# Cross-attention on one core: the mask moved from the scores to the probabilities, and a new order of TensorE's work in each round

**Trace summary.** One profiled execution on the slowest core, in us unless ns is written; L12 is line 12 of the kernel. 1 busy time (PEld: TensorE's weight loads), 2 busy tenths in 40 slices (PEclk: granted clock), 3 DMA queues, 4 the chain that ended last, 5 costly groups with the idle time before them and its releaser, 6 DMA issues. The chain is left out here.

```text
span 1423.2 us, 53389 instructions
## 1 busy us (share of the span) xinstructions
PE 1291.4 (91%) x23132; PEld 898.1 (63%) x23132; DVE 811.5 (57%) x2118; ACT 487.7 (34%) x716; POOL 396.2 (28%) x838
## 2 busy tenths in 40 slices
PE   5576749999999999999999999999998799999997
PEld 2344435777777777777777777777777644545443
DVE  1577745666666666666667666676665212232323
ACT  2133321444444444444444444444443322121210
POOL 0645432211311222221231222113111044343433
PEclk9777775999999999999999999999998899999999
DMA  7300001334343343343344334344344000000000
GB/s 222 101 0 0 0 0 42 98 105 122 113 120 112 113 129 93 125 125 101 116 120 119 103 123 121 96 129 120 105 140 84 2 1 0 1 14 1 13 0 27
DMA packets 72124, 112.41 MB, mean 79 GB/s; under 512 B 8828, under 2 KB 62332, under 8 KB 71932
## 3 DMA queue, kind: packets, MB, share of 16 engines
q1 hardware_dynamic: 71932, 109.39, 25.9%
HBM read 107.55 MB, written 1.84 MB: 77 GB/s over the span
## 5 line engine op out<-in xcount | busy, mean ns | idle before, releaser
L803 DVE TENSOR_REDUCE mx<-ps 112x1 f32<-112x500 f32 (+1 forms) x768 | 489.4, 652 | 202.6 <-PE ps L686 200.9
L686 PE MATMUL ps<-ctxT,qbd 32*112 32x500 f32 x1536 | 581.7, 635 | 20.4 <-POOL ctx_ones L645 8.3
L909 ACT ACTIVATE probsT<-ps 125x896 f32<-125x896 f32 x384 | 352.2, 917 | 470.5 <-PE ps L731 465.0
L715 PE MATMUL ps<-qbd,ctxT 32*125 32x112 f32 x6144 | 435.9, 281 | 0.5 <-issue 0.5
L715 PEld LDWEIGHTS ps<-qbd,ctxT 32*125 32x125 f32 x6144 | 377.1, 187 | 3.0 <-issue 1.4
L686 PEld LDWEIGHTS ps<-ctxT,qbd 32*112 32x112 f32 x1536 | 185.6, 175 | 159.6 <-DVE mx L803 85.1
L746 PE MATMUL ps<-probsT,ctx_ones 125*32 125x56 f32 x12288 | 207.4, 216 | 3.1 <-issue 2.9
L746 PEld LDWEIGHTS ps<-probsT,ctx_ones 125*32 125x32 f32 x12288 | 168.6, 111 | 31.9 <-issue 4.4
L731 PE MATMUL ps<-mT,sel 32*125 32x448 f32 x768 | 179.1, 462 | 1.1 <-DVE ps L824 0.7
L1343 DVE TENSOR_TENSOR gated<-silu,ps 128x448 f32<-128x448 f32 x48 | 29.7, 618 | 181.0 <-ACT silu L1249 181.0
L602 POOL TENSOR_TENSOR nm_split<-nm,unit 112x4 fp32r<-112x4 f32 x64 | 13.3, 207 | 399.3 <-DVE nm L814 397.9
(11 more groups left out here) (132 smaller groups left out, 1133.3 us busy)
## 6 DMA issues: line engine op xcount, KB each, us to landing
ctxT<-in_ctxT SPq DMA_DIRECT2D x64, 750.0 KB, 7.0
ctxN<-in_ctx SPq DMA_DIRECT2D x32, 1500.0 KB
xT<-in_xT SPq DMA_DIRECT2D x1, 1792.0 KB, 9.2
X<-in_x SPq DMA_DIRECT2D x2, 896.0 KB
out<-out_rows SPq DMA_DIRECT2D x32, 56.0 KB
w<-in_w13T SPq DMA_DIRECT2D x1, 1536.0 KB, 8.0
b<-in_b13T SPq DMA_DIRECT2D x8, 96.0 KB, 8.0
w<-in_w2T SPq DMA_DIRECT2D x1, 768.0 KB, 9.6
```

The source lines that it names most:

```text
L686: nc.tensor.matmul(ps[0:PR, bank, 0:UN], qbd[rows, npar, k, :, :].rearrange("p h n -> p (h n)"), cT[rows, npar, k, u * UN:(u + 1) * UN], s ...
L715: last = nc.tensor.matmul(ps[0:KT, 2 * (h % 2) + j, t * PR:(t + 1) * PR], cT[rows, par, k, at:at + KT], qbd[rows, par, k, :, :].rearrange( ...
L803: nc.vector.reduce_max(mx[:, p, u:u + 1], ps[0:PR, bank, 0:free], AX.X).then_inc(s_mx, 1)
L909: nc.scalar.activation(pT[:, h % 4, :, :], ps[0:KT, bank:bank + 2, 0:RG * PR], ACT.Exp).then_inc(s_ex, 1)
```

**Timings so far.**

| | before |
|---|---|
| median of three runs | 1419.98 us |
| the profiled execution's own time | 1425.01 us |
| its span | 1423.2 us |
| TensorE products, busy | 1291.4 us, 91% |
| TensorE weight loads, busy | 898.1 us, 63% |
| VectorE, busy | 811.5 us, 57% |
| ScalarE, busy | 487.7 us, 34% |
| GpSimd, busy | 396.2 us, 28% |
| from 400 to 600 us: TensorE / weight loads / VectorE / ScalarE | 195.91 / 149.00 / 137.47 / 85.19 us |
| granted clock of TensorE, 400 to 600 us | 1.00 |

**Reference program.**

```python
# q: [32, 56, 256] (after the first layer norm), k = v = ctx_2048: [32, 1500, 256], 16 heads of 16
scores = jnp.einsum('bhqd,bhkd->bhqk', qh, kh) / math.sqrt(hd)
qi = jnp.arange(Sq)[:, None] + (Sk - Sq)
ki = jnp.arange(Sk)[None, :]
causal = ki <= qi
scores = jnp.where(causal[None, None], scores, -10000.0)
attn = jax.nn.softmax(scores, axis=-1)
out = jnp.einsum('bhqk,bhkd->bhqd', attn, vh)
...
x = _layernorm(x + _L0_xattn_ref(x, ctx_2048, ctx_2048), axis=-1)
```

**Change tried.** The mask is now applied to the exponentials in SBUF. In the first two rounds of each three, a small extra product puts the maximum's share plus -10000 into 56 spare columns of each score bank; the exponential covers them too, and VectorE copies them over the masked probabilities three rounds later. The shift stands right behind the scores; one set of value products, four rounds back, follows it in every round. The first of the key score tiles goes between the two maxima units. The turned maximum goes to spare columns of the output bank, as a product in the rounded type, at the end of rounds 5 and 11. The probabilities have six buffers instead of four.

```diff
-MU = (4, HR - 2)
+MU = (5, HR - 1)
+LAG = 4
...
-            if h in MU:
-                units.append((par, h, "m"))
...
-        pT = sb("probsT", [KT, 4, 2, RG * PR])
+        pT = sb("probsT", [KT, 6, 2, RG * PR + T])
...
+        MC = 2 * PG * T
+        EC = RG * PR
...
+                for c, part in ((2, -8192.0), (3, MASKED + 8192.0)):
+                    nc.gpsimd.memset(nh[:].bitcast(F32).rearrange("p (r c) -> p r c", c=32)[:, :, c:c + 1],
+                                     part).then_inc(s_k, 1)
...
-                def turn_max(i, par, h, first=False, begun=0):
-
-                    bank = bank_free(i, (par, h, "m"), first, begun)
+                def turn_max(i, par, h):
+
                     pe.wait_ge(s_lo, i * 4 + par * 2 + MU.index(h) + 2)
-                    nc.tensor.transpose(ps[:, bank, 0:PR], nh[:].bitcast(F32), cst[0:PR, 0:PR]).then_inc(s_mp, 1)
+                    nc.tensor.matmul(ps[:, O, MC:MC + PR], nh[:], one[:], start=(i == -1), stop=True,
+                                     skip_group_check=True).then_inc(s_mp, 1)
...
                 def shift(i, par, h):
...
-                    if g == NU - 1:
-                        pe.wait_ge(s_tm, i * 8 + par * 4 + h // NU + 1)
                     for j in range(PG):
                         rows = slice(32 * (PG * rr + j), 32 * (PG * rr + j) + 32)
+                        if g < 2:
+
+                            nc.tensor.matmul(ps[0:KT, 2 * (h % 2) + j, EC:EC + T], sel_low[rows, :],
+                                             mT[rows, k, g * T:(g + 1) * T], start=False, stop=True,
+                                             skip_group_check=True)
                         nc.tensor.matmul(ps[0:KT, 2 * (h % 2) + j, 0:RG * PR], sel[rows, :],
                                          mT[rows, k:k + 1, :].to_broadcast([32, RG, PR]), start=False, stop=True,
                                          skip_group_check=True).then_inc(s_ma, 1)
...
                 def values(i, par, h):
...
                     pe.wait_ge(s_ex, i * 2 * HR + par * HR + h + 1)
+                    if g == NU - 1:
+                        pe.wait_ge(s_tm, i * 8 + par * 4 + h // NU + 1)
+                    if h + LAG in (MU[0] + 1, HR) and (i, par, h) != (NB, 1, HR - LAG):
+
+                        pe.wait_ge(s_mT, i * 4 + par * 2 + (h + LAG) // (2 * NU) + 1)
...
-                            if h in MU and not (last_body and par == 1 and h == MU[1]):
-                                turn_max(i, par, h, first)
                             if (par, h) == (0, FIN) and not first:
                                 finish(i - 1, bank_free(i, (0, FIN, "f")))
-                            if not (last_body and par == 1 and h >= LEAD):
-                                for j in range(PG):
-                                    maxima_scores(i, par, h, j, first)
-                            if par == 0 and h == 0:
-                                if first:
-                                    pe.wait_ge(s_sel, 2)
-                            keys(i, par, h)
-                            for back in ((3,), (), (4, 3))[h % NU]:
-                                if h >= back:
-                                    values(i, par, h - back)
-                                elif not (first and par == 0):
-                                    values(i - 1 + par, 1 - par, HR + h - back)
+                            scored = not (last_body and par == 1 and h >= LEAD)
+                            if scored:
+                                maxima_scores(i, par, h, 0, first)
+                            keys(i, par, h, range(1))
+                            if scored:
+                                maxima_scores(i, par, h, 1, first)
+                            keys(i, par, h, range(1, 4))
                             shift(i, par, h)
+                            if h >= LAG:
+                                values(i, par, h - LAG)
+                            elif not (first and par == 0):
+                                values(i - 1 + par, 1 - par, HR + h - LAG)
+                            if h in MU and not (last_body and par == 1 and h == MU[1]):
+                                turn_max(i, par, h)
...
                 def mask(i, par, h):
 
-                    dve.wait_ge(s_st, i * 16 + par * 8 + h // NU * 2 + 2)
+                    dve.wait_ge(s_ex, i * 2 * HR + par * HR + h + 1)
...
                     nc.vector.memset(seen[:], 0.0)
-                    bank = 2 * (h % 2)
-                    o = ps[64:KT, bank:bank + 2, 3 * PR:4 * PR]
                     lo, hi = CONST["last_keys"]
-                    nc.vector.copy_predicated(
-                        o, cst[64:KT, lo:hi].bitcast(I32).unsqueeze(1).to_broadcast([KT - 64, 2, PR]),
-                        fill[64:KT].unsqueeze(1).to_broadcast([KT - 64, 2, PR])).then_inc(s_tm, 1)
+                    for p in range(2):
+                        last = nc.vector.copy_predicated(
+                            pT[64:KT, h % 6, :, (RG - 1) * PR + p * T:(RG - 1) * PR + (p + 1) * T],
+                            cst[64:KT, lo:lo + T].bitcast(I32).unsqueeze(1).to_broadcast([KT - 64, 2, T]),
+                            pT[64:KT, (h - 2 + p) % 6, :, EC:EC + T])
+                    last.then_inc(s_tm, 1)
...
-                                    mask(i, par, h)
+                                    if h >= NU:
+                                        mask(i, par, h - NU)
+                                    elif not (first and par == 0):
+                                        mask(i - 1 + par, 1 - par, HR + h - NU)
...
                 def exponentials(i, par, h):
...
-                        act.wait_ge(s_pv, i * 2 * HR + par * HR + h - 3)
+                        act.wait_ge(s_pv, i * 2 * HR + par * HR + h - 5)
+                        if g == 0:
+                            act.wait_ge(s_tm, i * 8 + par * 4 + h // NU - 1)
                     bank = 2 * (h % 2)
-                    nc.scalar.activation(pT[:, h % 4, :, :], ps[0:KT, bank:bank + 2, 0:RG * PR],
+                    cols = EC + T if g < 2 else EC
+                    nc.scalar.activation(pT[:, h % 6, :, 0:cols], ps[0:KT, bank:bank + 2, 0:cols],
                                          ACT.Exp).then_inc(s_ex, 1)
...
                         for h in range(HR):
+                            if h == LAG and not (first and par == 0):
+                                evacuate(i - 1 + par, 1 - par)
+                            exponentials(i, par, h)
                             if h in MU and not (last_body and par == 1 and h == MU[1]):
                                 place_max(i, par, h)
-                            if h == 2 and not (first and par == 0):
-                                evacuate(i - 1 + par, 1 - par)
-                            exponentials(i, par, h)
```

More of the change, by code:

```diff
@@ L46 @@
 for _name, _width in (("ident", P), ("head", HB), ("head2", 2), ("causal", T), ("tail", TAIL), ("last_keys", PR),
-                      ("row_start", 1), ("sel", 1), ("cos", D), ("sin", D), ("pick0", P), ("pick_step", P),
+                      ("row_start", 1), ("sel", 1), ("sel_low", 1), ("cos", D), ("sin", D), ("pick0", P), ("pick_step", P),
                       ("pick1", P), ("weight_rows", 2), ("iota", E), ("grp", CG)):
@@ L73, in constants @@
     put("sel", (row[:, None] % 32 < 2).astype(np.float32))
+    put("sel_low", (row[:, None] % 32 < 4).astype(np.float32))
     half = DH // 2
@@ L542, in cross_attention @@
         sel = sb("sel32", [P, KT], F32R)
-        fill = sb("fill", [P, 1])
+        sel_low = sb("sel_masked", [P, KT], F32R)
+        one = sb("ident_rounded", [PR, PR], F32R)
         seen = sb("seen", [P, 1])
@@ L558, in cross_attention @@
         s_mp, s_mT = sem("m_turned"), sem("mT_ready")
-        s_st, s_tm, s_ma, s_ex = sem("last_keys_scored"), sem("last_keys_masked"), sem("shifted"), sem("exp_ready")
+        s_tm, s_ma, s_ex = sem("last_keys_masked"), sem("shifted"), sem("exp_ready")
         s_pv, s_aT, s_at = sem("attended"), sem("aT_ready"), sem("attended_turned")
@@ L587, in _ @@
                 pool.wait_ge(s_k, 3)
+                for c, part in ((2, -8192.0), (3, MASKED + 8192.0)):
+                    nc.gpsimd.memset(nh[:].bitcast(F32).rearrange("p (r c) -> p r c", c=32)[:, :, c:c + 1],
+                                     part).then_inc(s_k, 1)
+                pool.wait_ge(s_k, 5)
                 nat = cN[:].rearrange("p (a t h d) -> p a t h d", a=2, t=NT, d=DH)
@@ L666, in bank_free @@
                     par, h, kind = UNITS[m]
-                    if kind == "m":
-                        pe.wait_ge(s_mT, (i - back) * 4 + par * 2 + MU.index(h) + 2)
-                    elif kind == "f":
+                    if kind == "f":
                         pe.wait_ge(s_y0, i - back)
@@ L703, in finish, with keys @@
                     last.then_inc(s_at, 1)
-                def keys(i, par, h):
+                def keys(i, par, h, tiles):
```

(67 more changed lines are left out.)

**Effect.** New time over old: 0.9476, so faster.

The kernel after takes 1343.95 us (median; 1341.31 to 1347.95), against 1420.99 us before; the ratio is 0.9476, 95% interval 0.9453 to 0.9498. That is 77 us less. The forecast was 1325 us, 1270 to 1380.

The account below looks back on a forecast made before the run. It took the loop through three banks to bind, with neither engine full. A pass summed 38.4 + 1.5 + 2.4 + 4.8 to 47 us, saving 7, or 112 in sixteen; about 95 taken off gave 1325 us, range 1270 to 1380.

Parts of the forecast that it names:

- the loop through the three banks of maxima scores: Cross-attention: neither TensorE nor VectorE is full; this loop binds; maxima-score loads idle 101.6 us of 600, VectorE waits 124.6.
- one set of value products in every round: Cross-attention rounds: evening out the value products addresses stops worst around rounds without them, 0.76 us at the second unit.
- the mask's move out of the path: Cross-attention: takes the mask (0.46 us) from in front of the shift; it still costs VectorE about as much, later.
- The size of a plain round, 1.60 us: Cross-attention: a round with one set of values needs about 1.60 us; 24 of them make 38.4 us a pass.
- 4.8 and 1.5: Per pass: 8 masked rounds with VectorE behind by about 0.6 us, 4.8 us; turning and finishing, about 1.5 us.
- 17 for stops that stay: Whole kernel: some stops will stay, so about 95 us is taken off instead of the 112 us of sixteen passes.
- The small shift products: TensorE, two of three rounds: a new small matmul pair, allowed 0.15 us, 2.4 us a pass.
- The way to the slower side: Cross-attention: VectorE's maxima still pace the ring; small shifts' loads and changes cost about 0.1 us a round: 1450 us; slower 0.10.

**Why the forecast held in its size and failed in its cause.**

**That the loop through the three banks of maxima scores, and not a full engine, held the kernel back: right.** With nothing changed but the turned maximum put back into a slot of that ring, the kernel after lost 21 us of its 77. The idle time of the maxima scores' loads fell from 101.6 to 50.3 us in 600 with the whole change, and a pass over two batches from 53.97 to 49.55 us.

**That one set of value products in every round would remove those stops, as the chief gain: wrong.** With one set in every round as its only change the kernel before took 1418.1 us beside 1420.4, and with the uneven spread put back the kernel after took 1344.8 us beside 1344.0. There the spread did away with half of the waits for a bank (99 to 46.5 us in 600), but VectorE still stood 0.83 us for the key scores ahead of its mask, and the shift (the product that adds the negated maximum), no longer covered by two sets of values, now waited 31.7 us for the mask. In the kernel after, the spread saves 29.4 us of waits for VectorE in 600 us and costs 25.5 us of new idle time between shift and values.

**The main cause is how the turned maximum is handled.** Twice a batch TensorE turns the maxima. The kernel before did it ahead of a round's scores and through a slot of the ring of three banks; the kernel after does it at the end of the next round, into spare columns of another bank. A pass has 24 rounds, eight groups of three, and four of the groups turn a maximum. From before to after, the four that turn one fell from 29.1 to 25.0 us a pass, and the four others from 25.7 to 25.0: 4.1 of the 4.8 us gained in a full pass lie where a maximum is turned. Taking the turned maximum out of the ring and to its later place, in the rounded type, together with a key tile between the two units, six buffers and values four rounds back, took the time from 1418.1 to 1377.1 us, 41 us of 77, and all of it lies in the four groups that turn one (28.9 to 26.0 us; the others stayed at 25.7). The slot in the ring alone, put back in the kernel after, costs 21 us (1364.7): a round that holds a turned maximum, the second of its pass, took 2.82 us from shift to shift instead of 2.17. The later place is the likely second part, since the waits for a bank right ahead of the turning, 13.1 us in 600 with the even spread alone, are gone even where the slot is kept; no run had it alone. How the 41 us divide beyond that stays open.

**The key tile between the two units** was in the change and had no term in the forecast. With both units ahead of the key scores the kernel after takes 1359.9 us, 16 us more; behind a masked round the first key scores then load 0.35 us after the first unit and not beside it, and such a round took 2.26 us instead of 2.03. In the step from 1418.1 to 1377.1 us the tile brought nothing that the groups without a turned maximum show.

**That the mask's move out of the path would help: right, and mis-sized by being left out of the sum.** With the values ahead of the shift, the kernel took 1377.1 us with the mask on the scores and 1360.8 us with it on the probabilities: 16 us net of the small products. The mask on the scores costs more than its own 0.46 us: with the even spread alone VectorE stopped 0.83 us ahead of it, which put off that round's maxima and through them the next round's second unit (0.28 us), and the shift waited too (0.31 us). How the 16 us divide between these was not measured.

**The shift's new place ahead of the values had no term in the forecast, and is worth 17 us.** With the values ahead of the shift (and the output's evacuation one round earlier) the kernel took 1360.8 us. What that order costs is seen in part only: stops inside a set of values of 11.5 us in 600 instead of 6.3.

**The size of a plain round, 1.60 us, was too small.** It was read from the load of the second of a round's two score units, at 651.89 us behind a stop of 0.23 us, to the next round's first product. The round's own first unit (loads at 651.28 us), and the shift ahead of it, had gone before and ran under that stop. From shift to shift the same round took 2.30 us:

```profile
651.18 0.18 PEld L731 LDWEIGHTS ps<-mT,sel 32*125 32x125 f32 x2
...
653.48 0.18 PEld L731 LDWEIGHTS ps<-mT,sel 32*125 32x125 f32 x2
```

Back to back, from shift to shift, the kernel after needs 1.81 us, and 1.92 us with the small products. Sixteen times 1.92 and eight times 1.81 are 45.2 us, where the forecast had 24 x 1.60 + 2.4 = 40.8. The remaining 4.8 us of a full pass (49.96 us) are the eight rounds behind a masked one, turning included, with 3.8, and the finishing with 0.9. The forecast had 4.8 and 1.5 for these, 6.3, and no row behind either. So one error took off part of the other. The forecast's pass was still too short, 47 us where a full one takes 50. It took 7 us off each of sixteen passes, 112 us, and held back 17 for stops that stay. Measured, fourteen full passes gained 4.7 us each, the short last one nothing, and the stretch ahead of them 12.1 us, part of it clock. With the chief cause wrong and two sizes wrong in opposite directions, it is luck in good part that the time came within 19 us.

**The small shift products: taken as 0.15 us a round, measured 0.11.** The price was right in kind: each has its own load, 0.11 us ahead of the full shift's (1.92 us from shift to shift with them, 1.81 without).

**The way to the slower side** (bank stops unchanged, loads of the small shifts and changes between row groups and full height on top, 1450 us) had its second half: 0.21 us of idle loads behind every shift appeared. But with the values ahead of the shift that idle time was gone and a round still took about 1.8 us.

On that gap, the Trainium skill, TensorEngine Tiling (Array Packing), Key Properties, states that "Changing tiling mode (not just tile) drains the TensorE". The trace agrees in that the 0.21 us appear where full-height values follow the row-tiled shift, and shows also that they do not appear behind the short key products (no idle time ahead of the value loads at 659.21 us in the kernel with the values ahead of the shift). The Trainium skill, TensorE: Matmul & The Clock Gate, The mechanism, says that weight loads overlap running products only where the row groups differ; the trace agrees in part. In that same kernel the next round's key loads, where they are on other rows, began 0.01 us after the shift's loads (659.75 and 659.74 us). Where they are on the shift's own rows they began 0.11 us after them, at 658.05 us, and there too the shift's products still ran, by the profile from 657.97 to 658.42 us, with the ends of products modelled.

**What to carry to other kernels.**

A round's length is to be read from one point of it to the same point of the next, with no stop in either: a round that starts after a stop looks shorter by what ran under the stop. When a ring of buffers binds, count what else takes a slot of it and what stands in the in-order queue behind a wait for it; here two slots a batch and the place of one tile were worth more than an even load. Times of one kind of round, before and after, say where a change gained when it has many parts; one stop picked from a trace doesn't, as the same stop can stand in the other kernel. A wait on an engine that is not full still costs, if it puts off the work that frees the ring, and one idle time removed can come back as another of the same size, so the sum of both has to be compared.

**What else the runs showed.**

- The value products can stop in the middle of a set, at instructions that wait for no semaphore: at 627.73 us in the kernel after, with 10 of 32 loads left, for 0.86 us, and at 634.51 us in the kernel with the values ahead of the shift, with 8 left, for 1.48 us. What they wait for wasn't tried.
- The first pass runs under a changing granted clock, and kernels differ there. In the stretch from 240 to 270 us its mean was 0.73 before and 1.00 after. So some of the 12.1 us gained ahead of the first pass's end is clock. From 270 to 300 us the two kernels with one part of the change undone, the turned maximum in the ring and both units ahead of the key scores, were granted 0.83, and the kernel after 0.94; they reached the end of the first pass 7.0 and 6.2 us later. That is why the first of these parts costs less by the length of its full passes (about 1.0 us, 16 us in sixteen) than by the whole time (21 us). The second costs 1.1 us a pass, 17 us in sixteen.
